# A gated attention and expert block: gathered tiles in pairs through the MLP, and a packed copy of the up table

**Profiler page.** How to read it: one execution, slowest core, us unless ns; L and a number is a source line. 1 busy time by engine, 2 the same in 40 slices (tenths; PEclk the granted TensorE clock), 3 DMA queues, 4 the chain that set the end, 5 groups by cost and what they waited for, 6 DMA issues and landing times. The chain is left out here.

```text
span 1606.9 us, 22839 instructions
## 1 busy us (share of the span) xinstructions
PE 1265.8 (79%) x6360; PEld 1029.7 (64%) x6360; DVE 1014.2 (63%) x5131; ACT 566.7 (35%) x1505; POOL 912.4 (57%) x876
## 2 busy tenths in 40 slices
PE   4486878788877888878877888886788888787878
PEld 3365667567656666766755766675666667576667
DVE  6566867656676575667756665776566488566433
ACT  1143445323333333333433332333532334253233
POOL 3664556456555555645645655555555565565563
PEclk8698999899988998989989998999889899899999
DMA  4322222123221122222111222211123222111221
GB/s 138 96 76 69 62 72 57 51 57 94 83 53 42 46 65 55 81 83 58 46 41 36 78 73 80 61 47 38 47 55 90 57 72 56 36 34 49 67 79 47
DMA packets 109727, 101.52 MB, mean 63 GB/s; under 512 B 47596, under 2 KB 84588, under 8 KB 109152
## 3 DMA queue, kind: packets, MB, share of 16 engines
q0 software_dynamic: 69120, 57.72, 14.1%
q1 hardware_dynamic: 40048, 42.21, 8.4%
q10 hardware_dynamic: 432, 0.14, 0.0%
HBM read 264.64 MB, written 4.19 MB: 167 GB/s over the span
## 5 line engine op out<-in xcount | busy, mean ns | idle before, releaser
L454 POOL DMA_INDIRECT rows<-in_table,idx x864 | 899.6, 1041 | 672.2 <-PE ps_g L1068 292.3
L1068 PE MATMUL ps_g<-rows,diag 128*128 128x256 f32 x1728 | 469.3, 412 | 114.2 <-ACT diag L885 63.9
L1068 PEld LDWEIGHTS ps_g<-rows,diag 128*128 128x128 f32 x1728 | 341.9, 205 | 212.5 <-issue 94.4
L885 ACT ACTIVATE diag<-consts_sb,w 128x128 f32<-128x128 f32 x864 | 275.2, 389 | 414.2 <-DVE w L712 268.0
L702 DVE CUSTOM_DVE_ANT_0 products<-h,rows 128x256 f32<-128x256 f32 x864 | 345.8, 415 | 35.9 <-remote 24.7
L1032 PE MATMUL ps_sim<-wk_sb,ht_g 128*128 128x512 f32 x216 | 134.9, 778 | 88.4 <-ACT scored L928 30.5
L1032 PEld LDWEIGHTS ps_sim<-wk_sb,ht_g 128*128 128x128 f32 x216 | 50.7, 249 | 152.0 <-issue 132.6
L1044 PE MATMUL ps_u<-ht_g,wu_sb 128*128 128x128 f32 x864 | 110.4, 279 | 20.6 <-issue 14.2
L1054 PE MATMUL ps_g<-wd_sb,mlp_m 128*128 128x256 f32 x432 | 113.0, 403 | 4.7 <-issue 4.4
L1044 PEld LDWEIGHTS ps_u<-ht_g,wu_sb 128*128 128x128 f32 x864 | 103.6, 195 | 20.2 <-issue 13.2
L1044 PE MATMUL ps_a<-ht_g,wg_sb 128*128 128x128 f32 x864 | 108.2, 279 | 0.0
(11 more groups left out here) (139 smaller groups left out, 1459.9 us busy)
## 6 DMA issues: line engine op xcount, KB each, us to landing
up_sb<-in_table SPq DMA_DIRECT2D x48, 512.0 KB
rows<-in_table,idx POOLq DMA_INDIRECT x864
x_sb<-in_x SPq DMA_DIRECT2D x32, 128.0 KB
ctx_sb<-in_ctx SPq DMA_DIRECT2D x32, 128.0 KB
out_y<-o_sb SPq DMA_DIRECT2D x32, 128.0 KB
wg_sb<-in_wg_t SPq DMA_DIRECT2D x1, 1024.0 KB, 8.4
wu_sb<-in_wu_t SPq DMA_DIRECT2D x1, 1024.0 KB, 10.3
wd_sb<-in_wd_t SPq DMA_DIRECT2D x1, 1024.0 KB, 12.3
```

What stands on the lines that cost most here:

```text
L454: pool.indirect_dma_start(rows[:, GS * (n % RING) + j, :], None, table, bass.IndirectOffsetOnAxis(ap=idx[:, c.i % 2, GS * g + j:GS * g + j ...
L885: made = act.activation(diag[:, n % DIAGS, j - 1, :] if j else diag_last[:, :], ident, ACT.Copy, scale=w[:, c.i % 2, GS * g + j:GS * g + j ...
L1068: made = pe.matmul(ps_g[:, 0:D], diag[:, n % DIAGS, j - 1, :] if j else diag_last[:, :], up, start=(s == 0), stop=(s == SLOTS))
```

**Timings so far.**

| | before |
|---|---|
| time, median of 3 (lowest, highest) | 1325.99 us (1323.09, 1326.15) |
| span of the profiled execution | 1606.9 us |
| mean granted TensorE clock in it | 0.901 |
| TensorE matmul busy | 1265.8 us, 79%, 6360 records |
| TensorE weight load busy | 1029.7 us, 64% |
| VectorE busy | 1014.2 us, 63% |
| GpSimd busy | 912.4 us, 57% |
| ScalarE busy | 566.7 us, 35% |
| mean DMA engine share, queue of the loads | 8.4% |
| mean DMA engine share, queue of the gathers | 14.1% |
| matmuls ps_g<-rows,diag (expert sums) | 469.3 us busy, 1728 records |
| matmuls ps_a and ps_u<-ht_g (MLP up, gathered) | 108.2 + 110.4 us busy, 864 records each |
| longest wait of TensorE by cause: ps_g L1068 <- ACT diag L885 | 73.4 us in 32 times |

**Reference program.**

```python
# attention (per tile; C = 128 rows, 8 groups of 16 rows)
t, p, g = Wt @ ctx, Wp @ layernorm(x), Wg @ ctx
att = sum(p * g, per group) * 0.125
xn = groupnorm(Wz @ (att * t)) * gamma + beta
x = x + tanh(g_xattn) * (xn + ctx)
# feed-forward, hid = layernorm(x)
q = hid @ Wq.T
sim = einsum('pbthn,hkpn->pbthk', q, keys)
...
indices, scores = the 8 best of the 8 x 8 sums of each head
w = silu(einsum('btd,bthkd->bthk', hid, down_embed[indices])) * softmax(scores)
experts = einsum('bthk,bthkd->btd', w, up_embed[indices])
mlp = (silu(hid @ Wg.T) * (hid @ Wu.T)) @ Wd.T
x = x + tanh(g_ffn) * (mlp + experts)
```

**Modification.**

- Two consecutive gathered tiles form a pair. Their transposed activations lie side by side (ht_g is [P, 2, KT, 2, P]), and a chunk of MLP up is one matmul of 256 moving columns in place of two of 128. The pair's MLP is done in four steps, in the segments in which the halves stood, over two windows; a step handles two of the eight chunks for both tiles.
- There are two banks ps_g0 and ps_g1, one per tile of the pair. The first expert sum of tile c waits for g_finished >= c - 1 in place of c. Both tiles of a pair are finished and stored together, in segment 2 of the window after the pair; the last tile stands alone.
- The bank ps_p is gone: the attention's p product and the statistics reuse columns 0 to 255 of ps_gz, so p waits until g has been copied. The g and z products are issued at the end of the segment NORM_X, one segment earlier than before, and p at the end of its segment.
- The up half of the table is copied once, by 8 DMAs from DRAM to DRAM near the start, into up_blocks, in which every partition's part of a block is contiguous. The 40 up loads of the dense tiles read it. The first waits for all 8 copies.
- To make room, products is bfloat16 (only a discarded output), two attention weights lie in weight_t, and x1_g has five buffers.

```diff
+    def mlp_step(win, half):
+        return win // 2, 2 * (win % 2) + half
+    def done_by(win):
+        if win % 2 == 0:
+            return G[max(win - 2, 0):win]
+        return G[win - 1:] if win == windows else []
...
-        ht_g = sb("ht_g", [P, 2, KT, P])
+        ht_g = sb("ht_g", [P, 2, KT, 2, P])
-        products = sb("products", [P, GS, D])
+        products = sb("products", [P, GS, D], BF16)
...
+            def pack_up(k):
+                sp.dma_start(up_blocks[k, :, :, :].rearrange("p x d -> x p d"),
+                             table[512 * k:512 * (k + 1), D:2 * D].rearrange("(x p) d -> p x d", p=P)).then_inc(up_packed, 16)
...
-                             table[512 * k:512 * (k + 1), D:2 * D].rearrange("(x p) d -> p x d", p=P)).then_inc(block_loaded[k % 2], 16)
+                if d.i == 0 and k == 0:
+                    sp.wait_ge(up_packed, 16 * BLOCKS)
+                sp.dma_start(up_sb[:, k % 2, :, :], up_blocks[k, :, :, :]).then_inc(block_loaded[k % 2], 16)
...
             load_down(0)
             load_down(1)
+            for k in range(BLOCKS):
+                pack_up(k)
...
             def z_stats(n):
-                dve.wait_ge(g_copied, n.at + 1)
+                dve.wait_ge(p_ready, n.at + 1)
...
             def attn_p(n):
                 pe.wait_ge(xn_ready, n.at + 1)
-                pe.matmul(ps_p[:, 0:D], wp_attn, xn[:, :], start=True, stop=True).then_inc(p_ready, 1)
+                pe.wait_ge(g_copied, n.at + 1)
+                pe.matmul(ps_gz[:, 0:D], wp_attn, xn[:, :], start=True, stop=True).then_inc(p_ready, 1)
...
+            def pair_up(p, k):
+                T = len(pair(p))
+                key = ("mlp", False, p, k)
+                for of, ready, taken, fill, weights_ in ((ps_a, a_ready, a_taken, a_fill, wg_sb),
+                                                        (ps_u, u_ready, u_taken, u_fill, wu_sb)):
+                    need(pe, taken, fill[key])
+                    for q in range(HC // T):
+                        chunk = HC // T * k + q
+                        for kt in range(KT):
+                            made = pe.matmul(of[:, T * P * q:T * P * (q + 1)], weights_[:, kt, P * chunk:P * (chunk + 1)],
+                                             ht_g[:, p % 2, kt, 0:T, :], start=(kt == 0), stop=(kt == KT - 1))
+                    made.then_inc(ready, 1)
+            def pair_down(p, k):
+                T = len(pair(p))
+                key = ("mlp", False, p, k)
+                pe.wait_ge(u_taken, u_fill[key] + 1)
+                if k == 0 and T == 2:
+                    need(pe, g_finished, 2 * p)
+                for q in range(HC // T):
+                    chunk = HC // T * k + q
+                    for t, n in enumerate(pair(p)):
+                        made = pe.matmul(g_sum(n), mlp_m[:, gates[key] % 2, P * (T * q + t):P * (T * q + t + 1)],
+                                         wd_sb[:, chunk, :], start=(t == 1 and chunk == 0),
+                                         stop=(T == 2 and t == 0 and chunk == INTER // P - 1))
+                made.then_inc(m_used, 1)
...
             def experts(n):
...
                 if g == 0:
-                    need(pe, g_finished, c.i)
+                    need(pe, g_finished, c.i - 1)
...
                     for n_, step in attending(win, seg):
-                        if step == PRODUCTS:
-                            attn_gz(n_)
-                            attn_p(n_)
...
                     if seg == 3 or seg == 5:
-                        mlp_up(c, (seg - 3) // 2)
+                        pair_up(*mlp_step(win, (seg - 3) // 2))
                     if seg == 6:
-                        mlp_down(c, 0)
+                        pair_down(*mlp_step(win, 0))
...
+                    for n_, step in attending(win, seg):
+                        if step == NORM_X:
+                            attn_gz(n_)
+                        if step == PRODUCTS:
+                            attn_p(n_)
```

More of the change, by code:

```diff
@@ L101, in gated_block @@
     RING = 6
+    X1S = 5
     DIAGS = 3
@@ L134, in attending, with pair @@
                 yield n, GROUPS * win + seg - n.begin
+    def mlp_step(win, half):
+        return win // 2, 2 * (win % 2) + half
+    def pair(p):
+        return G[2 * p:2 * p + 2]
+    def done_by(win):
+        if win % 2 == 0:
+            return G[max(win - 2, 0):win]
+        return G[win - 1:] if win == windows else []
     def steps(table_of, here):
@@ L155, in gated_block @@
             if seg == 3 or seg == 5:
-                number(a_fill, "mlp", False, win, (seg - 3) // 2)
-                number(u_fill, "mlp", False, win, (seg - 3) // 2)
+                number(a_fill, "mlp", False, *mlp_step(win, (seg - 3) // 2))
+                number(u_fill, "mlp", False, *mlp_step(win, (seg - 3) // 2))
             for k in steps(TURN_TABLE_AT, (win, seg)):
@@ L186, in gated_block @@
                     maxima[d] = len(maxima)
-            if seg == 2 and win > 0:
-                ends[G[win - 1]] = len(ends)
+            if seg == 2:
+                for n in done_by(win):
+                    ends[n] = len(ends)
             if seg == 3 and win + 1 < windows:
@@ L191, in gated_block @@
             if win < windows and (seg == 4 or seg == 6):
-                gates["mlp", False, win, (seg - 4) // 2] = len(gates)
+                gates["mlp", False, *mlp_step(win, (seg - 4) // 2)] = len(gates)
     assert len(ends) == len(maxima) == B and len(gates) == 2 * B
@@ L203, in sem @@
             return stack.enter_context(nc.semaphore(name))
-        attn_sb = sb("attn_sb", [P, 4, P])
+        up_blocks = nc.dram_tensor("up_blocks", [BLOCKS, P, XC, D], F32, kind="Internal").ap()
+        attn_sb = sb("attn_sb", [P, 2, P])
         wzt_sb = sb("wzt_sb", [P, P])
@@ L219, in gated_block @@
         group_mean = consts_sb[:, 1, :]
-        wp_attn, wg_attn, wt_attn, wz_attn = (attn_sb[:, k, :] for k in range(4))
+        wp_attn, wg_attn = (attn_sb[:, k, :] for k in range(2))
         x_sb = sb("x_sb", [P, 2, D])
         ctx_sb = sb("ctx_sb", [P, 2, D])
-        x1_g = sb("x1_g", [P, 4, D])
+        x1_g = sb("x1_g", [P, X1S, D])
         x1_d = sb("x1_d", [P, 2, D])
@@ L282, in gated_block @@
         keys_sb = weight_t[0:KN, NH2 * D:NH2 * D + NH2 * NKEYS].rearrange("p (a b) -> p a b", b=NKEYS)
-        ps_p = bank("ps_p")
+        fold = NH2 * (D + NKEYS)
+        wt_attn, wz_attn = (weight_t[:, fold + P * k:fold + P * (k + 1)] for k in range(2))
+        fold_sb = weight_t[:, fold:fold + 2 * P].rearrange("p (a b) -> p a b", b=P)
         ps_gz = bank("ps_gz")
@@ L288, in gated_block @@
         ps_u = bank("ps_u")
-        ps_g = bank("ps_g")
+        ps_g = [bank("ps_g0"), bank("ps_g1")]
         ps_d = bank("ps_d")
-        STAT = D
+        STAT = 0
         x_loaded = [sem("x_loaded0"), sem("x_loaded1")]
@@ L296, in gated_block @@
         keys_loaded = sem("keys_loaded")
+        up_packed = sem("up_packed")
         last_loaded = sem("last_loaded")
@@ L358, in x1_of, with g_sum, paired @@
         def x1_of(n):
-            return x1_d[:, n.i % 2, :] if n.dense else x1_g[:, n.i % 4, :]
+            return x1_d[:, n.i % 2, :] if n.dense else x1_g[:, n.i % X1S, :]
         def ht_of(n):
-            return ht_d[:, n.i % 2, :, :] if n.dense else ht_g[:, n.i % 2, :, :]
+            return ht_d[:, n.i % 2, :, :] if n.dense else ht_g[:, n.i // 2 % 2, :, n.i % 2, :]
         def bank_of(k):
             return ps_sim[k % 2], s_ready[k % 2], s_taken[k % 2], s_fill[k % 2]
+        def g_sum(n):
+            return ps_g[n.i % 2][:, 0:D]
+        def paired(n):
+            return len(pair(n.i // 2)) == 2
         def mlp_key(n, hf):
@@ L392, in load_down @@
                              table[512 * k:512 * (k + 1), 0:D].rearrange("(x p) d -> p x d", p=P)).then_inc(block_loaded[k % 2], 16)
+            def pack_up(k):
+                sp.dma_start(up_blocks[k, :, :, :].rearrange("p x d -> x p d"),
+                             table[512 * k:512 * (k + 1), D:2 * D].rearrange("(x p) d -> x p d", p=P)).then_inc(up_packed, 16)
             def load_up(d, k):
@@ L399, in load_up @@
                     sp.wait_ge(raised, BLOCKS * d.i + k - 1)
-                sp.dma_start(up_sb[:, k % 2, :, :],
-                             table[512 * k:512 * (k + 1), D:2 * D].rearrange("(x p) d -> p x d", p=P)).then_inc(block_loaded[k % 2], 16)
+                if d.i == 0 and k == 0:
+                    sp.wait_ge(up_packed, 16 * BLOCKS)
+                sp.dma_start(up_sb[:, k % 2, :, :], up_blocks[k, :, :, :]).then_inc(block_loaded[k % 2], 16)
             load(by_at[0])
-            sp.dma_start(attn_sb[:, :, :], attn_w).then_inc(attn_loaded, 16)
+            sp.dma_start(attn_sb[:, :, :], attn_w[:, 0:2, :]).then_inc(attn_loaded, 16)
+            sp.dma_start(fold_sb, attn_w[:, 2:4, :]).then_inc(attn_loaded, 16)
             sp.dma_start(keys_sb, keys_t).then_inc(keys_loaded, 16)
@@ L433, in _ @@
```

(62 more changed lines are left out.)

**Estimate beforehand.** TensorE was taken to bound the kernel, its matmuls filling 79% of the span. 1326 - 7.6 (wider operand) - 11 (waits) + 6 (packing) gave 1313 us, range 1294 to 1332.

**After the run.** Change in run time: +2.1%.

The kernel after takes 1353.44 us (median of 4, 1352.47 to 1354.73), the kernel before 1325.12 us beside it (1323.09 to 1326.15). The ratio is 1.0214, 95% interval 1.0201 to 1.0226: 28 us slower, and outside the stated range.

A forecast was written before the change was run, and what follows sets the result against it.

The forecast's parts named there:

- wider operand: MLP up of gathered tiles: 256-column matmuls save 0.07 us per block over 27 tiles x 4 blocks, 7.6 us gained.
- waits for the finish and for xn: TensorE's waits: some 10 us (finish) and 3 us (xn) gained in the stretched trace, worth about 11 us.
- packing: Copying the table's up half near the start: charged 6 us for the first gathers and loads behind it.
- the engines stand nearly idle from 20 to 36 us, so most of it hides: Start of the kernel: idle time hides most of the packed copy's 19 us or perhaps twice that; 6 us charged.
- 19 us over 16 engines was estimated: Packed copy: 4096 packets of 1 KB at 0.074 us each over 16 queues, perhaps twice that, both ends being DRAM.
- The forecast wait on xn: TensorE's waits on xn after start-up, 21.8 - 12.4 = 9.4 us, hidden by earlier products; only 3 counted.
- the way to end slower: VectorE, waiting for PRODUCTS to end and finishing two tiles together, loses its lead: some 0.7 us per tile, 32 tiles.
- the chain of dots, silu and diagonals: TensorE's waits for this chain make up what its matmuls lack of 100% of the span; taken as unchanged.
- The same rival: Slower end: VectorE's lost lead, 0.7 us a tile, plus packing holding up the first window 20 us; about 1340 us, slower 0.20.
- halving the finish wait: First expert sum: the second bank removes every other wait for VectorE's finish, half of 20.9 us, some 10 in the trace.
- The cheaper up loads bring nothing: Dense tiles' up loads from the packed copy: no gain, since no raise waits for a block.

**Why the prediction was wrong.**

The forecast was 1326 - 7.6 (wider operand) - 11 (waits for the finish and for xn) + 6 (packing) = 1313 us; 1353.4 was measured, against 1325.1 before. The packing cost about 13 us more than charged, the attention part 14 us where some 2.5 were to be gained, and the pairing gave 5.4 us where about 16 were counted. Together that is about 41 us; forecast and measurement are 40 apart.

**The main cause: the packing delays the start by 19 to 20 us, of the 28 us lost; 6 were charged.** The packed copy put alone into the kernel before took 1345.2 us against 1325.4; taken alone out of the kernel after, 1334.3 against 1353.4. It is the place in the order, not the traffic: with the same eight copies on the same queue, but issued between the later table blocks, the kernel took 1333.6 us. As the change has it they stand ahead of the third block of the down table, so SyncE is held 45.7 us in issuing them, the block goes out at 98.5 us instead of 64.0, and TensorE sits idle 17.4 us for it. Nothing makes this up later: with the packing alone, the third gathered tile starts 17.4 us late and those that follow 18 to 21 us late, to the end.

The step that failed was "the engines stand nearly idle from 20 to 36 us, so most of it hides". Two things in it were wrong.
- SyncE takes its instructions in order, and in that stretch it was waiting for VectorE to free a buffer of x (no issue from 12.2 to 43.6 us). The copies were issued from 45.5 us on, when the idle stretch was over. Idle DMA engines are of use only if the queue that should feed them is not itself waiting.
- The size was off: 19 us over 16 engines was estimated, "perhaps twice that". With the copies issued by ScalarE's queue, in a stretch in which nothing else was on the DMA engines, the mean share was 0.27 and the rate 97 GB/s, so 4.19 MB take 43 us. A share of 0.27 is about four engines of 16, and four packets were in flight most of the time. Each packet was even cheaper than estimated (0.272 x 16 x 32 us / 3043 packets = 0.046 us, estimated 0.074); what was missed is how few engines worked. The Trainium skill, DMA: Bandwidth & Descriptors, section "Why a DMA increments its semaphore by 16 and not by 1", says that a copy runs on the largest number of engines up to 16 that divides the slowest dimension of both sides. Source and destination here are both walked with x, of size 4, outermost; the trace agrees, 4 / 16 = 0.25 against 0.27. That an order with 128 outermost would be quicker was not tried.

**The attention's shared bank: 14 us lost where a gain of about 3 in the trace was counted.** The change puts the attention's product p into the bank of g and z, so p waits until ScalarE has copied g, and issues it at the end of its segment. The attention part put alone into the kernel before took 1339.7 us against 1325.4. The forecast wait on xn did go (18.5 to 12.4 us, all of it start-up), but it was small, and VectorE now waited 21.1 us for p, where it had waited 0.5, and 52.0 us for the group statistics against 41.7.

With p only issued late, in the bank it had before, the kernel took 1329.3 us: 4 of the 14 us by the median, though four of its ten runs took 1334.7 to 1336.8. Its trace already has 14.8 and 48.7 us of the same two waits, so their sum does not price the bank. With the bank shared and p early, TensorE waited 57 us for ScalarE's copy of g and the kernel took 1391.3 us.

So sharing the bank makes p depend on ScalarE, which forces p to a late place, and puts VectorE's statistics of z and a sum behind that late p as well, some 0.8 us of work. VectorE then gives its dots late, ScalarE its diagonals, and TensorE waits longer. In one window, one of four in which VectorE waited about 4.1 us for p, the wait for diagonals was 2.5 us before, 3.4 with the late place and 4.2 with the shared bank. That the same chain makes up the rest of the 14 us is argued and not shown.

The prediction named this path as the way to end slower and priced it at 0.7 us a tile, 22 us. The mean was 14.3 / 32 = 0.45 us, but it does not come evenly: in the trace with the attention part alone the second gathered tile started 2.6 us late, the tenth 2.7, the 23rd 11.0 and the last 10.1. The error was to give the path as a rival and not as a term of the sum, on the ground that the change leaves the chain of dots, silu and diagonals as it is. TensorE's wait at that chain's end was 56.7 us before, 59.5 with the attention part and 63.6 in after.

The same rival had the packing's 20 us too. Its own terms give more than its "about 1340": 1326 - 7.6 - 11 + 22 + 20 = 1349 us, 4 us below what was measured. So both losses were seen and given a chance of 0.20; left out of the sum, they took it off by 40 us.

**Waits cost twice where the clock falls.** In that one window the granted clock was 1.00 (2.4 GHz) after waits of 2.5 and 3.4 us and 0.51 (near 1.2 GHz) after the one of 4.2 us, and eight records took 3.50 us in place of 1.99. The length of the wait alone does not decide it: before, a wait of 2.77 us was followed by the usual pace and one of 2.32 us by a slower one. The mean granted clock goes 0.968 before, 0.964 with the attention part, 0.954 with the pairing on top, 0.946 with all. The same 1728 records of expert sums went from 427.7 to 432.5, 437.4 and 439.4 us busy. The Trainium skill, TensorE: Matmul & The Clock Gate, section "What's actually happening", names these two levels and says that activity releases the throttle; the trace agrees on the levels, 1.00 and 0.51 here, and the low one came after the engine had stood still.

**The pairing: right in sign and mechanism, smaller in size.** Pairing two tiles makes a chunk of MLP up one matmul of 256 columns in place of two of 128, and gives each tile of the pair a bank. After without the packing took 1334.3 us, 5.4 us less than the attention part alone; 7.6 us for the columns and, from halving the finish wait, some 8 more had been counted. The two profiled runs differ by only 1.4 us, so the traces explain a part of this. The finish wait halved, 18.9 to 8.5 us. The wide operand at full clock costs 1.72 us for eight records, where the narrow one had 1.79 for sixteen, as forecast. Yet the MLP up was busy 216.0 us against 217.2, so only 1.2 of the 7.6 us are seen: at the lower mean clock (0.954 against 0.964) total matmul busy time was 1157.2 us against 1155.4, with 832 records fewer. The fall of the clock ate what the columns gave: 95.2 us of that busy time fell into stretches at the lower level, against 74.2 with the attention part alone. If work takes half the time at the full level, the busy times without such stretches would be 1109.6 and 1118.3 us, 8.7 us apart (an estimate from these four numbers). Why the pairing brings more stretches at the lower clock is only argued: the waits for diagonals (64.5 against 59.5 us) and for the gate (18.5 against 16.2) are longer, and no run isolates them.

**The cheaper up loads bring nothing**, as forecast: with the copies spread, 1333.6 us against 1334.3 with none (lowest to highest 1332.5 to 1335.0 and 1333.5 to 1335.2).

**What to carry to other kernels.**

- Preparation that "hides in idle time" is priced by what stands behind it in its queue, and by when the issuing engine gets to it. Put long copies between the transfers that an engine will wait for, and not ahead of them; that alone was worth 20 us here.
- Before two products share a PSUM bank, ask which engine's read now comes between them, and what else was free to run without that read. The bank saved here was paid for with a dependence through three engines.
- When the spacing of TensorE's matmuls already follows the number of columns they move, wider operands save little: 1.79 to 1.72 us here, 4% of that group. The waits around them, and the clock after those waits, took back as much.

**What was not expected of the hardware.**

- Issuing is not free for copies from DRAM to DRAM in many packets: eight copies of 512 KB held SyncE 45.7 us and, on its own queue, ScalarE 35.6 us, so an engine that computes lost 35 us of work. On ScalarE's queue the first two issues took 1.2 and 1.7 us and each later one 5.3 to 5.8, about what 512 KB take at 97 GB/s (5.4 us): from the third on, copies were issued no faster than they drained. Spread out, a single issue took 0.6 to 0.7 us; the second of two in a row took 2.9 and 3.1.
- A copy whose outer dimension is 4 kept the share of the 16 DMA engines at 0.27 and 97 GB/s, with nothing else running.
- The first profile of the kernel before had a span of 1606.9 us and the second 1324.8, while the kernel takes about 1326 us. The cause is not known; waits and clocks of two kernels should be compared only from profiles whose spans are near their times.
